# The pause of POOL between gathers: 230 columns for the first 26 gathers, 320 for the others

## The diff under test

The tile keeps its 320 columns. The pauses ahead of gathers 1 to 25 write 230 of them, and those ahead of gathers 26 to 53 write all 320 as before. (Gather 0 has no pause.)

```diff
-PACE = 320
+PACE, PACE_EARLY = 320, 230
+EARLY_GATHERS = 26
...
-                    pool.memset(pace[:, :], 0.0).then_inc(paced, 1)
+                    length = PACE_EARLY if g < EARLY_GATHERS else PACE
+                    pool.memset(pace[:, 0:length], 0.0).then_inc(paced, 1)
                     pool.wait_ge(paced, g)
```

## What the kernel has to compute

```python
e = jnp.stack([tbl_f[ids[:, f]] for f in range(32)], axis=1)   # (2048, 32, 256)
dots = jnp.einsum('bnd,bmd->bnm', e, e)                        # all pairs
z = dots[:, iu, ju]                                            # i < j: 496 of them
h = jnp.concatenate([z, dense_ctx], axis=1)                    # 512 columns
h = jnp.maximum(h @ W_top1 + b_top1, 0.0)
h = jnp.maximum(h @ W_top2 + b_top2, 0.0)
y = h @ W_top3
```

## Where the time went without the edit

| | |
|---|---|
| median of 3 runs | 107.36 us (106.14 to 109.43) |
| profiled execution: time, span of the slowest core | 106.6 us, 104.9 us |
| spans of the 8 cores | 104.0 to 104.9 us |
| granted TensorE clock | 0.984 to 1.000 |
| busy of the span: PE, POOL, DVE, ACT | 91.3, 73.1, 48.7, 45.8 us |
| gathers (L345), 54 | 51.7 us busy, 957 ns each |
| pauses (L343), 53, 128x320 f32 | 20.1 us busy, 379 ns each |
| queue of the gathers (q0) | 7.08 MB, 25.0% of the time of 16 DMA engines |
| queue of the tables and weights (q1) | 6.78 MB, 26.2% |
| DMA busy share, 10 to 40 us | 1.01 to 1.03 |
| DMA busy share, 50 to 80 us | 0.27 to 0.30 |

### One profiled run, no edit

The page is one execution under the profiler, slowest core; times in us unless marked ns, Lnnn a source line. Parts: engine busy times, 40 slices in busy tenths (PEclk is TensorE's granted clock), DMA queues, the critical chain, the costliest instruction groups (busy, mean ns, idle before and its releaser), DMA issues.

```text
span 104.9 us, 1867 instructions; the slowest of 8 cores (104.0 to 104.9 us)
## 1 busy us (share of the span) xinstructions
PE 91.3 (87%) x683; PEld 84.4 (80%) x683; DVE 48.7 (46%) x120; ACT 45.8 (44%) x119; POOL 73.1 (70%) x117
## 2 busy tenths in 40 slices
PE   2999999998983956989999999999999854987992
PEld 3996888885973946979999999999999742975990
DVE  0007902807969776006463558643444423339121
ACT  6400013079896892143745256941516502423121
POOL 4577877878878778788788787787887877300000
PEclk9999999999999999999999999999999999999999
DMA  1799999999999998423223223133232232300000
GB/s 26 122 291 245 234 180 277 202 261 219 239 276 184 399 357 217 116 63 100 73 77 100 69 88 97 53 103 88 66 100 66 84 100 59 97 0 0 0 0 0
DMA packets 4382, 13.96 MB, mean 133 GB/s; under 512 B 1763, under 2 KB 1764, under 8 KB 3621
## 3 DMA queue, kind: packets, MB, share of 16 engines
q1 hardware_dynamic: 1782, 6.78, 26.2%
q0 software_dynamic: 2592, 7.08, 25.0%
HBM read 13.85 MB, written 0.00 MB: 132 GB/s over the span
## 4 chain that ended last, share of the span: by engine, by line
POOL 66%; issue 14%; PE 11%; DMA 5%; ACT 2%; DVE 1%
POOL X L345 47%; POOL pace L343 19%; PE dots_ps L441 4%; PE bank L467 4%; DMA X<-joined,rows_sb 3%; DMA ids_sb<-ids 2%; PE bank L479 2%; ACT Z L684 1%; PE bank L487 1%; PE xt_ps L458 1%; DVE T L602 0%; PE xt_ps L366 0%; ACT h L724 0%; DVE XT L549 0%; PE xt_ps L380 0%
## 5 line engine op out<-in xcount | busy, mean ns | idle before, releaser
L345 POOL DMA_INDIRECT X<-joined,rows_sb x54 | 51.7, 957 | 15.9 <-POOL pace L343 14.4
L441 PE MATMUL dots_ps<-XT 128*128 128x128 f32 x256 | 32.5, 276 | 0.9 <-DVE XT L549 0.5
L441 PEld LDWEIGHTS dots_ps<-XT 128*128 128x128 f32 x256 | 30.3, 192 | 1.6 <-DVE XT L549 0.7
L366 PE MATMUL xt_ps<-ident,X 128*128 128x128 f32 x104 | 16.2, 277 | 7.2 <-DVE XT L543 4.3
L343 POOL MEMSET pace<- 128x320 f32 x53 | 20.1, 379 | 0.1
L684 ACT ACTIVATE Z<-dots_ps 32x128 f32<-32x128 f32 x32 | 12.3, 386 | 16.9 <-PE dots_ps L441 12.5
L558 DVE COPY Z<-dots_ps 32x128 f32<-32x128 f32 x32 | 11.9, 371 | 16.6 <-PE dots_ps L441 15.7
L366 PEld LDWEIGHTS xt_ps<-ident,X 128*128 128x128 f32 x104 | 11.9, 141 | 9.0 <-DVE XT L543 5.3
L543 DVE COPY XT<-xt_ps 128x486 f32<-128x486 f32 (+13 forms) x35 | 9.8, 334 | 10.6 <-PE xt_ps L366 10.1
L410 PE MATMUL bank<-onehot,stage 125*128 125x256 f32 x64 | 14.2, 380 | 0.2 <-DVE onehot L573 0.2
L573 DVE TENSOR_TENSOR onehot<-dots_ps,row_of 125x1024 fp32r<-125x1024 f32 x10 | 11.7, 1216 | 5.2 <-PE dots_ps L394 5.2
(11 more groups left out here) (47 smaller groups left out, 51.0 us busy)
## 6 DMA issues: line engine op xcount, KB each, us to landing
stage<-tbl SPq DMA_DIRECT2D x5, 896.0 KB
w_sb<-w SPq DMA_DIRECT2D x1, 1024.0 KB
X<-joined,rows_sb POOLq DMA_INDIRECT x54, 9.7
stage<-tbl SPq DMA_DIRECT2D x5, 104.0 KB
w_sb<-w SPq DMA_DIRECT2D x1, 512.0 KB
ids_sb<-ids SPq DMA_DIRECT2D x1, 54.0 KB, 2.4
XT<-ids_looked SPq DMA_DIRECT2D x1, 5.0 KB
dense_sb<-dense_ctx SPq DMA_DIRECT2D x1, 16.0 KB
```

The costliest lines, as they stand in the source:

```text
L345: pool.indirect_dma_start(X[:, g % X_RING, :], None, joined, bass.IndirectOffsetOnAxis(rows_sb[:, g:g + 1], 0)).then_inc(gathered[g], 16)
L366: last = pe.transpose(turned_rows(u, h)[:, e * P:(e + 1) * P], X[:, g % X_RING, h * P:(h + 1) * P], ident[:, :])
L441: last = pe.matmul(dots_ps[g % 2][:, place, :], rows, rows, start=(h == 0), stop=(h == HALVES - 1))
```

## Measured

The kernel now needs 4.6% more time.

The changed kernel takes 111.88 us (median of 4 runs, 111.18 to 113.05) against 107.09 us of the kernel before (4 runs, 106.14 to 109.43). The ratio is 1.046, 95% interval 1.032 to 1.060: it is slower. The prediction was 105.3 us. Some executions of any of these kernels come out over 1.5% above the kernel's fastest, often with a lower clock on one die (cores 0 to 3 or 4 to 7); the ratio is taken over the others, the median over all.

What follows compares the result with a forecast made beforehand. POOL's gather chain to gather 51 (88.64 us) was taken as the bound, with TensorE's own path close behind at 86.35 us; 2.3 us earlier, less a little for two nearly equal limits, gave 2.1 us and 105.3 us, range 104.3 to 106.9.

Steps and rivals of the forecast that it cites:

- POOL's gathers set the end: POOL's chain of pause, issue and gather, 1.60 us a round, ends last, until gather 51 lands at 88.64 us.
- each shortened pause moves all later gathers: On POOL, 25 pauses cut by 0.09 to 0.10 us each issue all gathers from 26 on about 2.4 us earlier.
- the last gather which TensorE waits for would release it near 86.2 us: Gather 51, awaited by TensorE at 88.64 us before, would land about 2.4 us earlier.
- TensorE's own path allow 86.35 us: TensorE without gather waits (2.89 us idle) reaches its last such turn at 85.75 us, plus 0.6 us for the late table.
- the last small table lands 0.6 us later: Table ACT awaits until 34.42 us: gathers some 1.2 ahead, each worth 0.49 us of full DMA engines, delay it about 0.6 us.
- no ring buffer holds POOL back: On POOL, the units whose buffers it reuses were turned long before, so no wait for a buffer; no size given.
- The way to the other side: Denser gathers overuse full DMA engines, last table 5 us late, TensorE shifts beyond its idle time: 109.5 us; slower 0.08.
- the silent one: Unstated assumption on TensorE: closer gathers leave its path near 86.35 us, delayed only by the tables, with no signal cost.

## Looking back

### Why the prediction was wrong

The main cause: with the gathers closer together, TensorE's completion signals on one core came up to 4 us late, and ACT and DVE, which wait for them, started late. Core 7 took 111.3 us while the other seven took 102.2 to 103.0 us, and the slowest core is the time. The changed kernel run again took 110.4 us against 106.8 us, with one late core in all six executions. That it needs no more data is shown twice: with half of the rows in the close gathers it got worse (125.2 us), and the kernel before with nothing added but 318 waits on the idle SP engine took 112.15 us against 106.67 us. What is crowded, the events of a core or the records that the profiler takes of them, is not shown.

- That POOL's gathers set the end, and each shortened pause moves all later gathers: right. A pause of 230 columns took 0.30 us in place of 0.38 us, the distance fell from 1.605 to 1.53 us, and 25 of them are 1.9 us. The prediction had taken 0.09 to 0.10 us each, 2.4 us in all, which was a quarter too high: 0.08 us was measured.
- That the last gather which TensorE waits for would release it near 86.2 us, and TensorE's own path allow 86.35 us: near where nothing was disturbed, 85.98 us on the core that was read, but partly by luck. The pauses gave 1.9 of the 2.7 us there; 0.6 us came from a first gather that started earlier. Seven cores ended about 2 us earlier, where the sum had 2.1 us.
- That the last small table lands 0.6 us later, since the DMA engines are full: not seen in general. The split of that table began 0.4 to 1.6 us earlier on four cores and 0.6 us later on another.
- That no ring buffer holds POOL back: right; POOL never waited for a buffer.
- The way to the other side, that denser gathers crowd the full DMA engines and the last table lands 5 us late, at 109.5 us: the side was right and the mechanism wrong. With the close gathers moved behind the tables, where the DMA engines are about a third busy, the kernel took 122.9 us, 15% more than before; with half the bytes in those gathers it took 125.2 us.
- The step that failed is the silent one: that gathers 5% closer together leave TensorE's own path as it was but for the tables ("TensorE's own path near 86.35 us"), at no cost in the signals between engines. On core 7 the matmuls took their usual time by the records, but for the stretch at half clock, and yet their completion reached ACT and DVE up to 4 us late, and such delays came back to TensorE as waits, the largest 3.05 us ahead of the dots, since it works in lockstep with the two copying engines. The prediction also read one core, the slowest before, and took all eight to move alike; one of them took 8 to 9 us more than the seven others.

The loss comes with the smaller distance: with all gathers 1.60 us apart and nothing added, no signal was over 0.6 us behind in the kept trace, with gathers 26 to 53 at 1.56 us and the pauses untouched the slowest core takes 114.5 us, at 1.53 us 119.1 us, at 1.48 us 123.2 us. The first of these three is from another chip than the two others, whose executions overlap, so that the loss grows with each step is likely but not shown. But a distance of 1.60 us doesn't end it: in the changed kernel gathers 26 to 53 have it, and core 7's signals were still up to 2.2 us behind among them. It depends on how many gathers are close too: 12 of them gave 106.6 us, no change from 106.8 us, 25 of them gave 110.4 to 111.9 us. And it goes with the place on the chip: with the cores' inputs exchanged in two halves the same two cores, 5 and 7, were late.

The granted clock is a follower. On core 7 it fell to half (1.2 GHz) after TensorE had idled 3.05 us for want of ACT, and 20 matmuls took 4.10 us in place of 2.47 us, 1.6 us of the loss. The six cores whose signals were on time had one half-clock stretch each and made 102.2 to 102.7 us with it. The Trainium skill, page "TensorE: Matmul & The Clock Gate", Part 1, describes a gate that throttles the engine when it has been little used, and the trace agrees so far: the clock fell behind an idle stretch. Not behind each one: core 5 idled 2.77 us before 34.4 us and kept the full clock.

The Trainium skill, page "DMA: Bandwidth & Descriptors", section "Why a DMA increments its semaphore by 16 and not by 1", says that for a DMA issued from POOL all 16 engines post an increment of their own, whatever the transfer's shape. The traces agree: a gather of 64 rows left 16 events like one of 128, and halving the rows brought no relief. The Trainium skill, page "NOTIFIC — the notification-queue block", section 7.1, says that the block which writes trace records holds its producers back when its internal pipeline is full rather than lose a record there, and that this could throttle an engine. That would fit late TensorE completions during recording and their end with the last gather. But event records were lost (871 of about 1735 are left on core 7), for which that sentence doesn't account, and no run here shows the kernel unrecorded, so this stays an explanation that is not shown.

### What to carry to other kernels

Look at all cores in every execution before reading a chain: a change can make seven cores 2 us faster and the kernel 5% slower. Where a consumer starts long after its producer's recorded end and the wait is put down to "remote", compare the same pair on an undisturbed core: 0.04 us against 3 to 4 us here told a late signal from late work. Here 16 signals every 1.60 us beside a TensorE instruction every 0.11 us did no harm and every 1.56 us did, so before such a producer is sped up, fewer and larger operations are worth a try; no run here tried them. Waits aren't free either: 318 of them on an idle engine cost about 5 us. And as every time here was taken while the trace was being recorded, a loss of this kind is worth measuring without it before a change is given up.

### What the runs showed of the hardware

- Completion signals of TensorE are normally 0.01 to 0.02 us behind the recorded end of the matmul. With gathers 1.48 to 1.565 us apart, or with 318 waits added on SP, they fell behind on one to four cores, all of one die: by at most 2.4 us in the repeated change, 3.3 us with the waits, 5.9 us with the cores' inputs exchanged and 9 us with gathers 1.48 us apart (dots that ended at 63.16 us by their record were taken up at 72.21 us). At the latest 2 us after the last gather was issued they were on time again. After 25 close gathers they stayed up to 2.2 us behind at a distance of 1.60 us. With 12 close gathers one core's were up to 1.0 us behind, with none two signals of one core by 0.3 and 0.6 us.
- While late on core 5 with the late gathers 1.53 us apart, they came 0.15 to 0.19 us per matmul apart at 51.7 to 57.9 us, where the matmuls are recorded 0.11 us apart.
- Half the rows in a gather (64 of 128) shortened it on POOL only from 0.95 to 0.90 us.
- A memset of 230 columns took 0.30 us and one of 320 columns 0.38 us; a memset of 2 columns ahead of another took 0.11 us but delayed the next one by only 0.03 us.
- The trace of one die held 1728 to 1738 semaphore events a core, and that of the other 871 to 1261, in all eleven kept traces. On two of the three chips of the experiments the die with fewer was that of cores 4 to 7, on the third that of cores 0 to 3.
